# The rational filter's spectrum computed earlier, spread over batch norm's tail, two expert stages and window attention

**Trace summary.** The page is one execution under the profiler, slowest core; times in us unless marked ns, Lnnn a source line. Parts: engine busy times, 40 slices in busy tenths (PEclk is TensorE's granted clock), DMA queues, the critical chain, the costliest instruction groups (busy, mean ns, idle before and its releaser), DMA issues. The chain is left out here.

```text
span 835.6 us, 12948 instructions
## 1 busy us (share of the span) xinstructions
PE 622.2 (74%) x4476; PEld 412.3 (49%) x4476; DVE 521.9 (62%) x1402; ACT 332.1 (40%) x635; POOL 272.9 (33%) x233
## 2 busy tenths in 40 slices
PE   1797365766885579999579999677878573998864
PEld 1675254555764432322357878662322122984753
DVE  0254978652745565676568873446466897833897
ACT  1242021443552225445245452122433974931552
POOL 6726502313300110010456772312010798500420
PEclk9999786888998559899669995566888765999987
DMA  8931221000000100000100000040001000000011
GB/s 285 315 125 52 76 77 51 16 3 0 1 2 1 68 0 1 1 1 1 35 11 11 9 13 6 1 179 0 1 0 36 0 0 1 1 4 1 1 26 26
DMA packets 18781, 30.02 MB, mean 36 GB/s; under 512 B 6434, under 2 KB 15650, under 8 KB 18082
## 3 DMA queue, kind: packets, MB, share of 16 engines
q1 hardware_dynamic: 16162, 19.80, 7.7%
q0 software_dynamic: 2560, 9.44, 3.2%
HBM read 27.25 MB, written 1.05 MB: 34 GB/s over the span
## 5 line engine op out<-in xcount | busy, mean ns | idle before, releaser
L156 POOL TENSOR_TENSOR norm_rstd<-norm_var,minus_half 128x16 f32<-128x16 f32 x16 | 47.0, 2936 | 309.6 <-DVE norm_var L150 309.6
L1247 ACT ACTIVATE m_g<-PS,w_slot 128x512 f32<-128x512 f32 x96 | 60.8, 685 | 71.5 <-PE PS L1301 64.1
L1200 DVE TENSOR_TENSOR m_gw<-m_g,PS 128x512 f32<-128x512 f32 x96 | 61.3, 682 | 41.1 <-PE PS L1309 27.2
L1301 PE MATMUL PS<-m_xT,w_slot 64*128 64x512 f32 x192 | 71.9, 700 | 6.9 <-ACT m_g L1247 6.8
L1325 PE MATMUL PS<-m_gw,w_slot 128*64 128x512 f32 x192 | 57.3, 667 | 0.0
L2047 ACT COPY rat_xf<-PS 64x512 f32<-64x512 f32 x32 | 33.0, 1033 | 10.0 <-PE PS L2103 9.7
L1309 PE MATMUL PS<-m_gT,m_sel 48*128 48x512 bf16 x96 | 24.3, 421 | 16.3 <-DVE m_gw L1200 10.6
L252 PE MATMUL PS<-w_base,tok_windows 128*128 128x128 f32 x128 | 19.2, 319 | 22.6 <-DMA tok_windows<-in_emb,tok_ids 21.9
L232 POOL DMA_INDIRECT tok_windows<-in_emb,tok_ids x32 | 30.5, 954 | 12.9 <-issue 9.1
L138 DVE BATCH_NORM_STATS2 norm_halves<-H 128x6 f32<-128x64 f32 x256 | 33.8, 209 | 1.3 <-PEq L2637 1.2
L2103 PE MATMUL PS<-w_slot,norm_xn 128*128 128x512 f32 x32 | 24.4, 906 | 13.2 <-DVE norm_xn L1984 13.2
(11 more groups left out here) (341 smaller groups left out, 1673.0 us busy)
## 6 DMA issues: line engine op xcount, KB each, us to landing
rff_routed<-in_routed SPq DMA_DIRECT2D x64, 129.0 KB, 2.1
rat_hf<-in_rat_taps SPq DMA_DIRECT2D x1, 2048.0 KB, 7.8
w_slot<-in_w_rat SPq DMA_DIRECT2D x1, 1589.0 KB, 11.9
w_slot<-in_w_win SPq DMA_DIRECT2D x1, 1378.5 KB, 5.6
w_slot<-in_w_m SPq DMA_DIRECT2D x1, 1329.0 KB, 6.1
w_slot<-in_w_early SPq DMA_DIRECT2D x1, 1092.0 KB, 6.0
out<-H SPq DMA_DIRECT2D x8, 128.0 KB, 2.2
win_v<-win_v SPq DMA_DIRECT2D x8, 97.5 KB, 2.1
```

Of the source, the lines that this page charges most:

```text
L156: nc.gpsimd.tensor_tensor(N.rstd[:], N.var[:], C.minus_half[:], ALU.pow).then_inc(S["norm_rstd"], 1)
L1200: nc.vector.tensor_tensor(gw[:, i % 2, half, :], g[:, i % 2, half, :], gate_bank[half], ALU.mult)\
L1247: nc.scalar.activation(g[:, i % 2, half, :], hid_bank[(n - 1) % 3], ACT.Gelu, bias=b1[:, s:s + 1])\
L1301: nc.tensor.matmul(hid_bank[n % 3], w1[lane(half), s, :], pair_of(xT, pair)[lane(half)], start=True, stop=True).then_inc(S["hid_ps"], 1)
```

**Timings so far.**

| what | value |
|---|---|
| time, median of 3 | 833.07 us (832.74 to 838.56) |
| the profiled execution, own time | 837.44 us |
| its span | 835.6 us |
| busy PE / PEld | 622.2 (74%) / 412.3 (49%) us |
| busy DVE / ACT / POOL | 521.9 (62%) / 332.1 (40%) / 272.9 (33%) us |
| mean granted TensorE clock | 0.835 of full |

**Reference program.**

```python
h = h + L1_attn(layernorm(h))   # attention, then batch norm over all tokens, relu   ("batchnorm_attention")
h = h + L1_ffn(layernorm(h))    # 8 experts, hidden 128, top 2                       ("gelu_moe_128", again=True)
h = h + L2_attn(layernorm(h))   # attention in windows of 16                         ("window_attention")
h = h + L2_ffn(layernorm(h))    # 8 experts, hidden 64, top 2                        ("gelu_moe_64")
h = h + L3_attn(layernorm(h))   # the rational filter                                ("rational_convolution")
h = h + L3_ffn(layernorm(h))    #                                                    ("depth_ffn")

def L3_attn(x):                                        # x viewed as [32, 256, 64]
    a = concatenate([1, denumerator]); b = concatenate([0, numerators])    # 9 taps, 64 x 64 pairs of channels
    H_trunc = rfft(b, n=256) / rfft(a, n=256)
    H_tf = h0 + rfft(irfft(H_trunc, n=256), n=512)[0]
    Y = einsum('bli,ijl->blj', rfft(x, n=512, axis=-2), H_tf)
    return irfft(Y, axis=-2)[..., :256, :]
```

**Patch.** The spectrum is made ahead, by a class Filter that holds its buffers from the batch norm stage on. The taps are transformed in batch norm's tail (5 of 8 steps) and at the start of the first expert stage (3 steps); ScalarE (VectorE for one step) moves them out of PSUM. GpSimd takes sums and products in the first expert stage and the final scaling in the second. The reciprocals, cut from 8 of 512 columns into 32 of 128, go to VectorE: 16 in the second half of the first expert stage, 8 in the tail of window attention, 8 in the second expert stage. The rational stage starts with four forward chunks, and the other four stand among the response groups; VectorE makes three of the eight copies into xf, and the ring of PSUM banks of the response groups is 3 instead of 4. Batch norm's relu writes in place, and its transposes take three PSUM banks. Layer norm is applied in one pass instead of two in the expert and rational stages. The first expert stage loses its 24 unused transposes at the start, and window attention gets unused transposes: 16 ahead of its first chunk, then 5, 3 and 1 at every fourth rung of the ladder (rungs 58 to 228), and 2 and 4 (rungs 560 to 660).

```diff
+def norm_apply_fused(nc, v, S, x_of, N, xn, it):
+    v.wait_ge(S["norm_rstd"], it + 1)
+    for w in range(W):
+        for g in range(G4):
+            at = slice(w * G4 + g, w * G4 + g + 1)
+            ins = nc.vector.tensor_scalar(xn[:, w, g], x_of(w)[:, g, :], N.mean[:, at], N.rstd[:, at],
+                                          ALU.subtract, ALU.mult)
+            if g == 0:
+                ins.then_inc(S["norm_centred"], 1)
+        ins.then_inc(S["normed"], 1)
...
+            def move_spectra(s):
+                for k in range(2):
+                    C.filter.move(act, nc.scalar.copy, s, k, [PS[2 + k][:]])
+            move_spectra(0)
+            move_spectra(1)
             for c in range(CHUNKS):
                 at = slice(c * T, (c + 1) * T)
                 act.wait_ge(S["centred"], c + 1)
-                nc.scalar.activation(junk[:, at], FT[:, at], ACT.Relu, bias=C["bna_beta"]).then_inc(S["y"], 1)
+                nc.scalar.activation(FT[:, at], FT[:, at], ACT.Relu, bias=C["bna_beta"]).then_inc(S["y"], 1)
+            C.filter.square(act, 0)
+            move_spectra(2)
+            C.filter.square(act, 1)
+            move_spectra(3)
+            move_spectra(4)
...
+            def spectra(s):
+                for k in range(2):
+                    C.filter.transform(pe, C, s, k, [PS[2 + k][:, c, :] for c in range(2)])
+            pe.wait_ge(S["FT"], CHUNKS)
+            spectra(0)
             pe.wait_ge(S["lower_sum"], CHUNKS + 1)
             nc.tensor.matmul(PS[0][:, 0, 0:1], halves[lower, 0, :], running[:, CHUNKS:], start=True, stop=True)\
                 .then_inc(S["sum1_ps"], 1)
...
             nc.tensor.matmul(PS[0][:, 0, 2:4], halves[:, 0, :], both[:], start=True, stop=True)
             nc.tensor.matmul(PS[0][:, 0, 4:5], halves[:, 2, :], both[:, 0:1], start=True, stop=True)\
                 .then_inc(S["spread_ps"], 1)
+            spectra(1)
             for c in range(CHUNKS):
                 pe.wait_ge(S["y"], c + 1)
-                if c >= W:
-                    pe.wait_ge(S["h_new"], c - W + 1)
+                if c >= 3:
+                    pe.wait_ge(S["h_new"], c - 2)
                 for u in range(U):
                     at = c * T + u * P
-                    ins = nc.tensor.transpose(PS[c % W][:, 1, u * P:(u + 1) * P], junk[:, at:at + P], ident)
+                    ins = nc.tensor.transpose(y_banks[c % 3][:, u * P:(u + 1) * P], FT[:, at:at + P], ident)
                 ins.then_inc(S["y_ps"], 1)
+            for s in range(2, EARLY_STEPS):
+                spectra(s)
...
+            if again:
+                pool.wait_ge(S["parts"], 5)
+                C.filter.ratio(pool, 0, scratch[:])
+                norm_rstd(nc, pool, S, C, N, 1)
+                C.filter.ratio(pool, 1, scratch[:])
+                C.filter.ratio(pool, 2, scratch[:])
+                pool.wait_ge(S["parts"], 10)
+                for s in range(3, 6):
+                    C.filter.ratio(pool, s, scratch[:])
+                prepare_next_rstd(nc, pool, C)
+                for s in range(6, STEPS):
+                    C.filter.ratio(pool, s, scratch[:])
+            else:
+                add_x(0)
+                norm_rstd(nc, pool, S, C, N, 1)
+                add_x(1)
+                pool.wait_ge(S["parts"], 10)
+                for s in range(4):
+                    C.filter.scale(pool, s)
+                prepare_next_rstd(nc, pool, C)
+                for s in range(4, STEPS):
+                    C.filter.scale(pool, s)
...
+            if again:
+                for k in range(2):
+                    C.filter.move(v, nc.vector.tensor_copy, EARLY_STEPS, k, [banks[3 + 2 * k + c] for c in range(2)])
...
+                if again and i >= n_round:
+                    C.filter.invert(v, i - n_round)
+                elif not again and i in LATE_PIECES:
+                    C.filter.invert(v, 3 * STEPS + LATE_PIECES.index(i))
...
+            if again:
+                move_spectra(6)
+                move_spectra(7)
...
+                if again and 2 <= i < 8:
+                    C.filter.square(act, i)
...
-            rouse(nc, C, y_bank[1], 24 if again else 44)
+            if not again:
+                rouse(nc, C, y_bank[1], 44)
...
+            if again:
+                spectra(5)
             for k in range(2):
                 turn_x(0, k)
+            if again:
+                spectra(6)
             logits(0)
+            if again:
+                spectra(7)
             hidden(0)
             hidden(1)
+            pe.wait_ge(S["identb"], 1)
             turn_parts(0)
+            if again:
+                for k in range(2):
+                    pe.wait_ge(C.filter.moved[k], STEPS)
...
+                if 580 <= n < 644 and n % 8 == 4:
+                    C.filter.invert(vec, 2 * STEPS + (n - 580) // 8)
...
+                    pe.wait_ge(S["mixed"], 2)
+                    rouse(nc, C, PS[3][:, 1, :], 16)
+                if n == 560:
+                    pe.wait_ge(S["h_new"], W + 1)
+                if n % 4 == 0:
+                    if 58 <= n < 228:
+                        rouse(nc, C, PS[3][:, 1, :], 5 if n < 115 else 3 if n < 172 else 1)
+                    if 560 <= n < 660:
+                        rouse(nc, C, PS[0][:, 1, :], 2 if n < 620 else 4)
...
+EARLY_STEPS = 5
+LATE_PIECES = (2, 3, 4, 8, 9, 10, 11, 12)
+class Filter:
...
+    def transform(self, pe, C, s, k, to):
+        if s == 0 and k == 0:
+            pe.wait_ge(C.sem("coef"), C.count("coef"))
+            pe.wait_ge(self.loaded, 16)
+        if s:
+            pe.wait_ge(self.moved[k], s)
+        for c in range(2):
+            rows = slice((2 * k + c) * QUAD, (2 * k + c + 1) * QUAD)
+            self.nc.tensor.matmul(to[c], C["rat_spectrum"][rows, :], self.taps[rows, s * STEP:(s + 1) * STEP],
+                                  start=True, stop=True).then_inc(self.made[k], 1)
+    def move(self, engine, copy, s, k, parts):
+        engine.wait_ge(self.made[k], 2 * s + 2)
+        if s:
+            engine.wait_ge(self.moved[k], s)
+        raw = self.raw[s][:, k]
+        n = 2 // len(parts)
+        for j, ps in enumerate(parts):
+            ins = copy(raw[:, j * n:(j + 1) * n], ps)
+        ins.then_inc(self.moved[k], 1)
+    def square(self, act, s):
+        act.wait_ge(self.moved[1], s + 1)
+        self.nc.scalar.activation(self.of(s), self.raw[s][:, 1], ACT.Square).then_inc(self.squared, 1)
+    def ratio(self, pool, s, scratch):
+        pool.wait_ge(self.moved[0], s + 1)
+        pool.wait_ge(self.squared, s + 1)
+        of = self.of(s)
+        self.nc.gpsimd.tensor_tensor(self.inv[:, s], of[:, 0], of[:, 1], ALU.add).then_inc(self.power, 1)
+        num, den = self.raw[s][:, 0], self.raw[s][:, 1]
+        if s:
+            pool.wait_ge(self.sums, 2 * s)
+        self.nc.gpsimd.tensor_tensor(scratch, bcast(num[:, 1], 1, 2), den, ALU.mult).then_inc(self.terms, 1)
+        pool.wait_ge(self.terms, 2 * s + 1)
+        self.nc.gpsimd.tensor_tensor(den, bcast(num[:, 0], 1, 2), den, ALU.mult).then_inc(self.terms, 1)
+        pool.wait_ge(self.power, s + 1)
+        pool.wait_ge(self.terms, 2 * s + 2)
+        self.nc.gpsimd.tensor_tensor(of[:, 0], den[:, 0], scratch[:, 1], ALU.add).then_inc(self.sums, 1)
+        self.nc.gpsimd.tensor_tensor(of[:, 1], scratch[:, 0], den[:, 1], ALU.subtract).then_inc(self.sums, 1)
+    def invert(self, v, n):
+        s, k = n // 4, n % 4
+        at = self.inv[:, s, k * P:(k + 1) * P]
+        v.wait_ge(self.power, s + 1)
+        self.nc.vector.reciprocal(at, at).then_inc(self.inverted, 1)
+    def scale(self, pool, s):
+        pool.wait_ge(self.inverted, 4 * s + 4)
+        pool.wait_ge(self.sums, 2 * s + 2)
+        self.nc.gpsimd.tensor_tensor(self.of(s), self.of(s), bcast(self.inv[:, s], 1, 2), ALU.mult).then_inc(self.ready, 1)
...
+        by_dve = (1, 3, 5)
+        by_act = [c for c in range(CHUNKS) if c not in by_dve]
+        RING = W - 1
+        def copy_xf(copy, c):
+            for half in range(2):
+                for j2 in range(2):
+                    dst = xf[j2 * D:(j2 + 1) * D, :, :, :, j2, c + CHUNKS * half].rearrange("p t l x -> p t x l")
+                    ins = copy(dst, banks[6 + c % 2][half * D:(half + 1) * D, :].rearrange("p (t x l) -> p t x l", t=2, x=2))
+            return ins
...
-            def square(s):
-                pool.wait_ge(S["sq"], s + 1)
-                if s >= 2:
-                    pool.wait_ge(S["inv"], s - 1)
-                nc.gpsimd.tensor_tensor(q[:, s % 2], sq[:, s % 2, 0], sq[:, s % 2, 1], ALU.add).then_inc(S["q"], 1)
-            def ratio(s):
-                k = s % 2
-                pool.wait_ge(S["terms"], s + 1)
-                sums = terms[:, k, 0]
-                nc.gpsimd.tensor_tensor(sums[:, 0], terms[:, k, 0, 0], terms[:, k, 1, 1], ALU.add).then_inc(S["sums"], 1)
-                nc.gpsimd.tensor_tensor(sums[:, 1], terms[:, k, 0, 1], terms[:, k, 1, 0], ALU.subtract)\
```

(206 more changed lines are left out.)

20 lines of the change are left out of this document (10 added, 10 removed).

**After the run.** Change in run time: +3.7%.

The changed kernel takes 866.42 us (median of 10; 863.69 to 870.27) where the kernel before takes 835.94: a ratio of 1.037 (95% interval 1.035 to 1.040). The change made it slower by 30 us.

What follows compares the result with a forecast made beforehand. The rational stage was taken to be bounded by making the spectrum. From 833 us: less 42 there, plus 2 reciprocals, plus 3 batch norm's tail, less 2 dropped transposes, less 3 window attention, gives 791 us, between 777 and 808.

Steps and rivals of the forecast that it cites:

- The failed step: Spectrum steps on GpSimd, 2.34 us for a wide one, fit into whole stages of idle time; no cost entered.
- 2 back for the transposes: First expert stage: dropping 24 unused transposes gives about 2 us back.
- Taking the spectrum out of the rational stage: Rational stage, start to end of responses: about 48 us in place of 90, 42 us gone.
- a few us: Rational stage: VectorE's statistics and normalisation come first and hold the first response group back by a few us.
- 45 of the 48 us: Rational stage: ScalarE keeps five xf copies (20.9 us) and all response activations (24.2 us), 45 us together.
- Batch norm's tail: Batch norm's tail: extra work of ScalarE and TensorE costs 3 us.
- Reciprocals in the first expert stage: First expert stage: 16 reciprocal pieces on VectorE mostly fit between the gate products, charged 2 us.
- Window attention: Window attention's tail: added transposes may lift TensorE's clock but delay the first chunk; net gain 3 us.
- The way to end slower: Expert chain and GpSimd's steps slow each other, window transposes delay chunks, 48 steps lose 1 us each: about 840 us; slower 0.02.

**Why the prediction was wrong.**

The prediction was 791 us and faster; the kernel takes 866.4, slower than 835.9. The main cause: VectorE's normalisation and GpSimd's spectrum steps were put into the same stretches, and there a normalising instruction of VectorE is held until GpSimd's running instruction ends (ten of 16 in one batch, 1.3 to 2.4 us each in place of 0.30). In the first expert stage two batches of 16 instructions take 17.8 and 16.8 us, the gate products wait behind them, and TensorE is busy 3.3 of 19 us. With nothing changed but that GpSimd waits until VectorE has normalised, the kernel takes 820.6 us, 46 us less, and the batches take 3.7 and 3.6 us.

- The failed step: GpSimd's steps "have whole stages of idle time", so they were entered at no cost, and the one-pass normalisation was not priced at all. GpSimd was indeed idle there, but its time was not free, because its instructions held up VectorE's normalisation. First expert stage: predicted 0 (2 for reciprocals, 2 back for the transposes), measured +37.5 us; +5.6 us with GpSimd waiting. Second expert stage: not in the sum, measured +11.7 us; +8.8 us with GpSimd waiting, about 1.8 us of it the reciprocals (by cutting them to one column), the rest not isolated.
- The kernel before had the sign of it. In its rational stage, with GpSimd at the spectrum, one normalising instruction of 128x256 took 2.45 us; in the first expert stage, with GpSimd quiet, four took 1.42 us. These are two rows of its VectorE timeline:

```profile
314.96 1.42 DVE L172 TENSOR_TENSOR norm_xn<-norm_xc,norm_rstd 128x256 f32<-128x256 f32 x4
...
691.28 2.45 DVE L1984 TENSOR_TENSOR norm_xn<-norm_xc,norm_rstd 128x256 f32<-128x256 f32 x1
```

- Taking the spectrum out of the rational stage: predicted 42 us, from 90 to 48; measured 25.4 us, to 64.7. The mechanism was right, and two terms were short. VectorE's first eight normalising instructions took 10.8 us under GpSimd's memsets (1.9 us when GpSimd waits), and ScalarE stood still for 15.4 us until VectorE came to the first bias (5.6 us when GpSimd waits), which the estimate of "a few us" for the first group had too small. The row of ScalarE's timeline in the changed kernel:

```profile
724.29 0.73 ACT L2184 ACTIVATE rat_hf<-PS,rat_bias 128x128 f32<-128x128 f32 x2 [15.44 <-DVE rat_bias L2136]
```

  With GpSimd waiting, the stretch takes 54.5 us, 35.6 us less than before; ScalarE, whose work was to fill 45 of the 48 us, is busy for 39.9 of them.
- Batch norm's tail: predicted 3 us, measured 5.4 us at the next stage's start. ScalarE's last move out of PSUM ends at 289.1 us, where the stage's work ended at 283.7 before. This was read from the trace and not tried alone; with GpSimd waiting, whose program is the same up to there, it was 7.4 us.
- Reciprocals in the first expert stage: 2 us predicted. With GpSimd waiting, the stage took 122.7 us with them whole and 120.9 with each cut to one column. That step held, by one trace of each.
- Window attention: a gain of 3 us predicted, 1.0 us measured. The clock did rise (0.74 without the transposes, 0.91 with them, over the stage), but without them the stage took only 1.0 us longer, less than the same program differs between kernels (136.5 to 144.0 us). So the gain is not shown.
- The way to end slower was named, VectorE and GpSimd slowing each other, but priced at 1 us for each of 48 steps and given a chance of 2%. The mean loss of a normalising instruction is about as much (17.8 less 3.7 us over 16 is 0.9 us), but they stand in a row in front of the gate product, so a batch loses 14 us at once.
- The hold is not the whole miss. With it gone the kernel takes 820.6 us, still 30 us over the forecast: the rational stage to the end gives 34.1 us in place of 42, batch norm's tail and the two expert stages take 7.4, 5.6 and 8.8 us in place of 3, 0 and 0.

**What to carry to other kernels.**

Before work goes to an idle GpSimd, list what VectorE does in the same stretch: instructions of the forms that were held here stand in line with GpSimd's, one by one, and a batch of many small ones loses once for each GpSimd instruction that runs beside it. A view of how long the same VectorE instruction takes in stretches with and without GpSimd shows this in the kernel before. Where both must happen, a wait that keeps GpSimd out of VectorE's few microseconds is cheap: here it turned 3.7% slower into 2.2% faster (0.971 to 0.984 of the kernel before).

**What the runs showed of the hardware.**

Which VectorE instructions are held depends on their form, and on what GpSimd does. The one-pass form, `tensor_scalar` with one SBUF tensor in fp32, is held by every GpSimd instruction seen here, also by a memset, which reads nothing: 10.80 us for 8 instead of 1.88. `tensor_tensor` with two SBUF inputs is held by GpSimd's spectrum steps (with the two-pass normalisation put back, 11.5 us for 8 in place of 2.84) but not by the memset (0.42 us each under it in the same run), and not by one small GpSimd instruction that reads SBUF: in the kernel before, four of them took 1.42 us from 573.80 on, while GpSimd raised 128x16 values to a power for the layer norm (2.90 us from 572.77 on). Gate products with one SBUF and one PSUM input (1.21 to 1.29 us for two) and reciprocals (0.94 to 0.95 us) took the same with GpSimd running and idle.

The Trainium skill, page "SBUF — State Buffer", section "Who interferes with whom", states this rule: VectorE and GpSimd share a port pair that is held for a whole instruction; `tensor_scalar` can enter a mode that uses both port pairs, if its operands allow it, and then contends with GpSimd, two SBUF inputs contend only with one that reads SBUF, and one SBUF input outside that mode contends with none. This case's traces agree by the durations above, but for the power of 128x16, which reads SBUF and did not hold two SBUF inputs; why it did not stays open. The wait for the whole instruction shows in the batch of 17.76 us: beside GpSimd instructions of 1.26 and 2.39 us the held ones took 1.26 and 2.43 us.
